# Low-rank product of the last phase: from two 128-row matmuls to two 64-row matmuls on the two halves of TensorE's array

**Profile.** How to read it: one execution, slowest core, us unless ns; L and a number is a source line. 1 busy time by engine, 2 the same in 40 slices (tenths; PEclk the granted TensorE clock), 3 DMA queues, 4 the chain that set the end, 5 groups by cost and what they waited for, 6 DMA issues and landing times. The chain is left out here.

```text
span 1274.1 us, 18082 instructions
## 1 busy us (share of the span) xinstructions
PE 1257.7 (99%) x6938; PEld 1145.9 (90%) x6938; DVE 705.0 (55%) x1023; ACT 286.5 (22%) x532; POOL 103.9 (8%) x81
## 2 busy tenths in 40 slices
PE   9999999999999999999999989999999999999998
PEld 9999999999998888889999989988888888778887
DVE  5444343444456444444433567898645444698886
ACT  4111122111122000121111233343312222322222
POOL 0000010000000000000000011100000000042323
PEclk9999999999999999999999999999999999999999
DMA  5576764566768777865777864554668878966661
GB/s 207 212 258 234 273 224 140 201 229 231 291 212 284 251 253 239 256 237 205 283 238 262 299 234 154 172 192 149 224 241 294 293 260 279 359 233 236 232 224 73
DMA packets 94232, 298.51 MB, mean 234 GB/s; under 512 B 10162, under 2 KB 19426, under 8 KB 94178
## 3 DMA queue, kind: packets, MB, share of 16 engines
q1 hardware_dynamic: 94178, 297.86, 66.9%
HBM read 201.33 MB, written 97.01 MB: 234 GB/s over the span
## 5 line engine op out<-in xcount | busy, mean ns | idle before, releaser
L1894 PE MATMUL acc<-w_lo,x_hi 128*128 128x320 f32 (+2 forms) x1664 | 545.2, 340 | 0.0
L1887 PE MATMUL acc<-w_hi,x_hi 128*128 128x352 f32 x1152 | 357.8, 324 | 1.1 <-ACT w_hi L1033 1.1
L1887 PE MATMUL acc<-w_hi,x_lo 128*128 128x352 f32 (+1 forms) x1152 | 354.4, 321 | 0.0
L1894 PEld LDWEIGHTS acc<-w_lo,x_hi 128*128 128x128 f32 x1664 | 310.7, 189 | 21.2
L1887 PEld LDWEIGHTS acc<-w_hi,x_hi 128*128 128x128 f32 x1152 | 214.6, 189 | 1.3 <-DVE w_hi L1331 1.2
L1887 PEld LDWEIGHTS acc<-w_hi,x_lo 128*128 128x128 f32 x1152 | 214.6, 189 | 0.0
L1025 ACT ACTIVATE x_hi<-pool 128x1024 fp32r<-128x1024 f32 x78 | 82.5, 1057 | 528.5 <-PE acc L1894 339.0
L1880 PE MATMUL acc<-w_hi,x_hi 128*128 128x512 f32 x512 | 196.1, 393 | 0.0
L1880 PE MATMUL acc<-w_hi,x_lo 128*128 128x512 f32 x512 | 196.0, 393 | 0.0
L1299 DVE TENSOR_TENSOR x_lo<-pool,x_hi 128x1024 fp32r<-128x1024 f32 x78 | 95.2, 1221 | 71.6 <-ACT x_hi L1025 71.6
L1880 PEld LDWEIGHTS acc<-w_hi,x_hi 128*128 128x128 f32 x512 | 95.6, 187 | 22.1
(11 more groups left out here) (135 smaller groups left out, 1618.5 us busy)
## 6 DMA issues: line engine op xcount, KB each, us to landing
pool<-xT SPq DMA_DIRECT2D x154, 512.0 KB, 5.3
pool<-wT SPq DMA_DIRECT2D x40, 512.0 KB, 4.8
out<-pool SPq DMA_DIRECT2D x36, 512.0 KB, 2.8
w_sums<-pool SPq DMA_DIRECT2D x32, 512.0 KB, 4.4
s_sums<-pool SPq DMA_DIRECT2D x32, 512.0 KB, 7.7
pool<-s_sums SPq DMA_DIRECT2D x32, 512.0 KB, 6.3
w_raw<-w_sums SPq DMA_DIRECT2D x30, 512.0 KB, 6.3
b_stack<-b_stacks SPq DMA_DIRECT2D x64, 200.0 KB
```

The lines of the kernel that those rows point to most:

```text
L1887: return nc.tensor.matmul(acc[j][:, o, low:high], xs, w_hi[:, s, base + o * COLS_A + low:base + o * COLS_A + high], start=(k == 0 and part ...
L1894: return nc.tensor.matmul(acc[j][:, o, low:low + n], x_hi[:, j, k], w_lo[:, slot(ph, k), first:first + n], start=False, stop=end and (ph n ...
```

**Starting point.**

- time, median of 3 runs: 1276.86 us (1276.18 to 1276.86)
- the profiled execution: time, span: 1275.87 us, 1274.1 us
- PE busy, share of the span: 1257.7 us, 99%
- DVE, ACT, POOL busy: 705.0, 286.5, 103.9 us
- granted TensorE clock, mean: 0.999 of full speed
- mean DMA rate: 234 GB/s

**Computes.**

```python
# x: (32, 128, 2048), weight: (2048, 2048), A: (32, 16, 2048), B: (32, 2048, 16), all f32
result = jnp.einsum('bsd,od->bso', x, base_weight) + base_bias
A, Bw = lora_A_w[adapter_ids], lora_B_w[adapter_ids]
h = jnp.einsum('bsd,brd->bsr', x, A)
result = result + jnp.einsum('bsr,bor->bso', h, Bw)
return x + result
```

**Change tried.**

`pair_h_out` now copies all 128 rows of the turned h, so that the lower 64 rows of `h_stack` hold the same as the upper 64. `load_pair_b` brings the first 512 columns of B into rows 0 to 49 of `b_stack` and the last 512 columns into rows 64 to 113, with two DMAs of half the size. `pair_low_rank` contracts over 64 rows: the first matmul takes the upper rows and writes one bank, the second the lower rows and writes the other bank.

```diff
             def load_pair_b(p, s):
                 adapter = adapter_of(pair_row(p, s))
                 sp.wait_ge(lora_done, nth_of(p, s) - 1)
-                sp.dma_start(b_stack[0:COLS_B, s].bitcast(f32), b_stacks[bass.ds(adapter, 1), 1]).then_inc(b_in[s], DMA)
+                for half in range(2):
+                    rows = slice(half * P // 2, half * P // 2 + COLS_B)
+                    sp.dma_start(b_stack[rows, s, 0:BANK].bitcast(f32),
+                                 b_stacks[bass.ds(adapter, 1), 1, :, half * BANK:(half + 1) * BANK]).then_inc(b_in[s], DMA)
...
                 act.wait_ge(h_turned, nth_of(p, s) + 1)
                 act.wait_ge(lora_done, nth_of(p, s))
-                top = slice(0, P // 2)
-                nc.scalar.activation(h_stack[top], turned[top, 0:ROWS], COPY).then_inc(h_ready, 1)
+                nc.scalar.activation(h_stack[:], turned[:, 0:ROWS], COPY).then_inc(h_ready, 1)
...
                 n = nth_of(p, s)
-                pe.wait_ge(b_in[s], DMA * (3 * PAIRS + p + 1))
+                pe.wait_ge(b_in[s], DMA * (3 * PAIRS + 2 * (p + 1)))
...
                 for half, where in enumerate(wheres):
-                    mm = nc.tensor.matmul(bank(where), h_stack[:], b_stack[:, s, half * BANK:(half + 1) * BANK],
+                    rows = slice(half * P // 2, (half + 1) * P // 2)
+                    mm = nc.tensor.matmul(bank(where), h_stack[rows], b_stack[rows, s, 0:BANK],
                                           start=where == U, stop=s == 1, skip_group_check=where in (X11, V))
```

**Predicted.** TensorE's stream was taken to bound the last phase. Per product -0.23 + 2 x 0.16 + 2 x 0.06 = +0.21 us, +3.4 us for 16, or +1.4 us with loads hidden; between them +2.6 us: 1279.5 us, range 1273.2 to 1282.5.

**Outcome.** About level: a run takes 0.3% more time than it did.

| | before | changed |
|---|---|---|
| median | 1276.86 us (1275.92 to 1279.89, 8 runs) | 1281.83 us (1279.65 to 1283.47, 8 runs) |
| profiled execution: time, span | 1275.87, 1274.1 us | 1279.65, 1277.9 us |
| mean granted clock in it | 0.999 | 0.997 |

The ratio of the runs is 1.003, 95% interval 1.0021 to 1.0039: the change costs 3.8 us (2.7 to 5.0 us of 1276.86). The two medians alone lie 5.0 us apart, at the upper end of that interval.

A forecast was written before the change was run, and what follows sets the result against it.

The forecast's parts named there:

- TensorE alone sets the end: Last phase: matmuls follow one another almost without idle time, so time taken from or added to TensorE's stream moves the end equally.
- The 4.8 us of idle time: Last phase: TensorE's only idle time, 4.8 us, was put at the phase's start.
- the wider copy of h and the two half loads of B cost nothing: Copy into h_stack, second DMA issue and shorter rows for B: they lie beside TensorE's stream and were given nothing.
- the pair saves 0.23 us: Each low-rank product: halves side by side remove one matmul's 0.23 us, 3.7 us in all for 16 products.
- emptying and unhidden loads: Each change between 128-row and 64-row matmuls: TensorE empties (0.16 us) and a weight load shows (about 0.06 us), both twice per product.
- that 0.16 us shows twice: Each product: if TensorE must empty, a matmul's hidden last 0.16 us (0.39 less 0.23) shows going in and out.
- about 0.06 us: Each product: cost of one weight load that isn't hidden, counted twice; read from a 0.45 us matmul in place of 0.39.
- The sum of +0.21 us for each product: Each low-rank product: -0.23 + 2 x 0.16 + 2 x 0.06 = +0.21 us, +3.4 us for 16.
- The value given, 2.6 us above before: Whole kernel: +2.6 us, a value taken between +1.4 and +3.4 us, giving 1279.5 us.
- two sums (1.4 and 3.4 us): All 16 products: +3.4 us if TensorE empties and weight loads show, +1.4 us if the loads stay hidden.
- The way to the other side: Products: no emptying, loads hidden, halves together; saves 3.7 us, giving 1273.2 us; chance of faster by over 0.2%: 0.33.

**Why the change made the kernel slower.**

**The cause.** From the second pair on TensorE works off the last phase without a gap, so what a product adds there moves the end. Running the two halves side by side saves 0.23 us for each product, as hoped. But each product now stands as an island of 64-row matmuls between 128-row ones, and going in and coming out costs 0.39 us: the stretch around a product grew from 0.92 to 1.08 us. Of the 16 products, 14 count, and in the profiles they make 2.4 us; the runs measured 3.8 us (2.7 to 5.0). The two products of the first pair cost nothing: behind them TensorE waits for VectorE, and the second pair began 24.72 us after the start of the phase before as after the change. With 64-row matmuls that don't share the time the stretch was 1.31 us, and with four of them in pairs again 1.31 us, so the price belongs to the two changes of form and not to the matmuls. With TensorE's idle time before the second pair filled with matmuls in both kernels, which holds the clock there in most runs, the two were 1.6 to 2.7 us apart (medians and ratios).

**What the price is made of.** At a change the weight load doesn't begin under the matmul ahead, as the others in the stream do, but together with its own matmul (both at 1155.50, and both at 1155.93). The trace shows two parts each time: 0.08 to 0.09 us in which TensorE starts nothing (0.31 us from one start to the next in place of 0.23), and 0.11 us for a load that lies open (the first 128-row matmul behind the island holds TensorE 0.34 us in place of 0.23, and the next load starts 0.11 us after its own). The pair's 0.43 us is the same sum: 0.23 + 0.11 + 0.09. In and out together make 0.39 us, and less the 0.23 saved that is the 0.16 us. The split into these two parts is read from the starts; no run changed one of them alone.

The Trainium skill's "TensorEngine Tiling (Array Packing)", Key Properties, says that changing the tiling mode drains TensorE; the trace agrees, with 0.08 to 0.09 us of empty time at each change. The Trainium skill's "TensorE: Matmul & The Clock Gate", Part 3, says that matmuls on different row groups run concurrently, about 4 ns apart at their starts; the trace agrees here too, with 0.50 us for both where one is recorded at 0.49 us, and 0.003 to 0.004 us between their starts.

**The prediction, step by step.** That TensorE alone sets the end was right from the second pair on. The 4.8 us of idle time that were put at the phase's start lie there only with 1.8 us; the other 3.0 us stand before the second pair and take in what the first two products cost, so 14 products count and not 16. That the wider copy of h and the two half loads of B cost nothing was right: with these alone the kernel took 0.9994 of the time before (0.9982 to 1.0006). That the pair saves 0.23 us was right. That emptying and unhidden loads come on the way in and on the way out was right, and both terms were mis-sized, in opposite directions: "that 0.16 us shows twice" (0.39 less 0.23, by which the records of successive matmuls overlap) came to 0.08 to 0.09 us each time; "about 0.06 us" for a load that isn't hidden came to 0.11 us. The sum of +0.21 us for each product was +0.16 us. The value given, 2.6 us above before, was taken between two sums (1.4 and 3.4 us) and not worked out. That it lies so close to the 2.4 us of the products is luck in part: the two terms err against each other. The runs' ratio says 3.8 us, and 2.6 lies just below its interval. The way to the other side (nothing empties, everything hides, 3.7 us saved) fell on the loads: none hid at a change.

**What the clock has to do with it.** The prediction left it out. In the profiled execution of the changed kernel 1.6 us are lost to a clock at half behind 2.8 us of idle time before the second pair; the profile before had none of that behind 3.0 us. The change isn't the cause. With the loads and the copy alone, and 128-row matmuls, the clock fell at the same place. Of 31 runs of the kernel before, 23 had a mean granted clock of 0.997 or less, like the changed kernel's 8 runs (0.996 to 0.997). And with this idle time filled in the kernel before, 3 of 11 runs had 0.997, where 17 of 21 had it unfilled beside them. The profile of before (0.999) was one of the few without the fall.

A mean of 0.997 stands for more than one fall: the changed kernel's profile has a second one at 745 us, in a phase that the change doesn't touch. Of all profiles the three with two falls have 0.997, the three with one 0.998 to 0.999, the two with none 0.999 and 1.000. Such falls also move the start of the last phase: two profiles of the changed kernel with the idle time filled began it at 1101.5 and at 1104.5 us, and 1.6 of these 3.0 us come from a fall at 762 us that only the later one had.

About 1.4 us between the 2.4 us shown and the 3.8 us measured stay open. The fall may have come more often in the 8 runs of the changed kernel than in the 8 beside them, for which there is no record of the clock, or it is scatter. Runs at one clock fit the first: at 0.997 seven runs of the changed kernel average 1281.4 us and 20 of the 31 runs of the kernel before 1278.7 us, 2.7 us apart. But these were run at different times, so it isn't shown.

**What to carry to other kernels.**

Packing two small contractions onto the halves of the array pays only if enough packed matmuls stand between the change into their form and the change back: here in and out cost 0.39 us against 0.23 us saved by one pair, so one pair loses. By the rows two pairs in a row take 1.31 us where four 128-row matmuls would take 0.23 + 4 x 0.23 + 0.23 = 1.38 us, an estimate that wasn't run; gather such products, or leave them at 128 rows with zeros in between. What such a product costs counts only where TensorE sets the pace: ahead of a wait for another engine, as at the end of the first pair here, it was lost in the wait. And compare the granted clock of two profiles before their difference is put down to the change: 1.6 us of 3.8 here came and went with the execution.

**What the runs showed of the hardware that was not expected.**

A 64-row weight load isn't shorter than one of 128 rows (183 and 188 ns recorded for 128 columns), and a 64-row matmul of 512 columns, once its form is set, goes at the pace of a 128-row one (0.23 us). And the length of the idle time before the second pair didn't decide on the clock: it stayed at 2.4 GHz behind 3.0 us in the profile of before, and fell to 1.2 GHz behind 3.0 us with the half loads alone and behind 2.8 us in the changed kernel. It fell even behind 2.4 us with two pairs of halves, and behind 1.8 us with 64-row matmuls on the upper rows only. Filled up to 0.6 and 0.7 us of idle time, it stayed at 2.4 GHz in all three profiles.
